# Attention reordered by a recalibrated plan with 12 probability slots; x halves reloaded on a signal of their own

### Which function is being tuned?

```python
def reference(x, Wq, Wk, Wv, Wo, W_base, b_base, W_router, lora_A, lora_B):
    xn = _layernorm(x)                                        # x: 2 x 2048 x 1024
    ...
    logits = jnp.einsum('bhqd,bhkd->bhqk', rope(q), rope(k)) * scale
    attn = jax.nn.softmax(jnp.where(causal, logits, lowest), axis=-1)
    out = jnp.einsum('bhqk,bhkd->bhqd', attn, v).transpose(0, 2, 1, 3).reshape(b, s, 1024)
    ...
    probs = softmax(xn @ W_router.T); topk_p, topk_i = top_k(probs, 2)   # gates w, normalised
    h = jnp.einsum('td,erd->ter', xn, lora_A)
    lora = jnp.einsum('ter,eor,te->to', h, lora_B, w) * 2.0
    return x + out @ Wo.T + (xn @ W_base.T + b_base) + lora
```

### Which lines change?

It does five things. The feed-forward part's halves of x are loaded again on a signal that TensorE gives after the last base product of their tile (`xt_used`), no longer on the end of its adapters (`acc_ok`). The probabilities get 12 slots (`NP`, addressed by `place`). The plan has new costs, separate times for when an engine is free and when its result is seen, separate costs for going into and out of the values, and another choice: values begin with two events in hand (`ENOUGH`) and work queued ahead for VectorE and ScalarE (`RESERVE`), and go on until these have been dry for `HUNGER`. Normalisation is four items in the plan instead of one. The output weights are loaded in the output stage instead of during attention, and the 37 KB per partition of `early` are free after the feed-forward part.

```diff
-NP = 8
+NP = 12
...
+def place(g, t):
+    return (NS * g + t) % NP
...
-    LOAD, SWITCH, DRAIN, WAKE, LEAD = 105, 88, 190, 50, 0.62
+    LOAD, ENTER, LEAVE, AFTER, DRAIN, WAKE, SEEN, LEAD = 105, 92, 145, 105, 148, 50, 50, 0.5
     LATENCY = {"sp": {"maxima": 2000, "load": 5000}}
+    TIMES = {"high": (173, 267), "take": (494, 597), "upper": (476, 597), "lower": (597, 678), "columns": (635, 717),
+             "invert": (190, 253), "rows": (645, 727), "norm": (605, 690)}
+    ENOUGH = 2
+    FIRST = {"max": -1000, "logits": 0}
+    RESERVE = {"max": 1000, "logits": 1600}
+    HUNGER = {"max": 1200, "logits": 1400}
...
+    def in_hand(self):
+        n, time = 0, self.now + self.ENTER
+        while n < self.ENOUGH and self.at["value"] + n < self.ends["value"]:
+            done = self.ready(self.needs("value", n))
+            if done is None or done > time:
+                break
+            g, e = self.event(n)
+            time += 1.667 * (BANK - q_from(sums_of(g).events[e][1]))
+            n += 1
+        return n
...
-        fed = {k: self.behind(k) for k in ("max", "logits")}
-        feed = [k for k in fed if k in can]
+        dry = {k: self.free[e] + sum(x[3][0] for x in self.queue[e]) for k, e in (("max", "dve"), ("logits", "act"))}
+        feed = [k for k in ("max", "logits") if k in can]
         if "value" in can:
-            full = fed["max"] >= 2 and fed["logits"] == RING
-            go_on = self.mode == "values" and all(fed[k] for k in feed)
-            if full or go_on or not feed:
+            start = self.in_hand() >= self.ENOUGH and all(dry[k] >= self.now + self.RESERVE[k] for k in feed)
+            go_on = self.values and all(dry[k] > self.now - self.HUNGER[k] for k in feed)
+            if start or go_on or not feed:
                 return "value"
-        return min(feed, key=fed.get) if feed else None
+        return min(feed, key=lambda k: dry[k] + self.FIRST[k]) if feed else None
...
-                self.post("dve", ("norm", g, c), 2350, [("value", g, e), ("take", g, c)])
-                self.post("act", ("upper", g, c), 600, [("norm", g, c)])
-                self.post("dve", ("lower", g, c), 690, [("upper", g, c)])
-                self.post("sp", ("store", g, c), 760, [("lower", g, c)])
+                self.post("dve", ("columns", g, c), self.TIMES["columns"], [("value", g, e)])
+                self.post("dve", ("invert", g, c), self.TIMES["invert"], [("columns", g, c)])
+                self.post("dve", ("rows", g, c), self.TIMES["rows"], [("invert", g, c)])
+                self.post("dve", ("norm", g, c), self.TIMES["norm"], [("rows", g, c), ("take", g, c)])
+                self.post("act", ("upper", g, c), self.TIMES["upper"], [("norm", g, c)])
+                self.post("dve", ("lower", g, c), self.TIMES["lower"], [("upper", g, c)])
+                self.post("sp", ("store", g, c), (760, 760), [("lower", g, c)])
...
-                    if g == 3 and c == CH - 1:
-                        for k in range(KT):
-                            sp.dma_start(early[:, k, 0:HID], wo[k * P:(k + 1) * P, :]).then_inc(wo_in[k], 16)
...
-            def normalise(g, c):
-                n = CH * g + c
+            def columns(g, c):
                 dve.wait_ge(v_ok, NE * g + sums_of(g).summed(sums_of(g).chunk_sums[c][-1]))
                 dve.transpose(sum_t[:], sum_ps[:]).then_inc(sum_t_ok, 1)
-                dve.wait_ge(sum_t_ok, n + 1)
+            def invert(g, c):
+                dve.wait_ge(sum_t_ok, CH * g + c + 1)
                 dve.reciprocal(recip_t[:], sum_t[:].rearrange("p (b k) -> p b k", k=HD)[:, :, 0]).then_inc(recip_ok, 1)
-                dve.wait_ge(recip_ok, 2 * n + 1)
+            def rows(g, c):
+                dve.wait_ge(recip_ok, CH * g + c + 1)
                 dve.transpose(sum_ps[:].rearrange("p (b k) -> p b k", k=HD),
-                              recip_t[:].unsqueeze(2).broadcast_to([P, BANK // HD, HD])).then_inc(recip_ok, 1)
-                dve.wait_ge(recip_ok, 2 * n + 2)
+                              recip_t[:].unsqueeze(2).broadcast_to([P, BANK // HD, HD])).then_inc(rows_ok, 1)
+            def normalise(g, c):
+                n = CH * g + c
+                dve.wait_ge(rows_ok, n + 1)
                 dve.wait_ge(o_left, n + 1)
                 dve.tensor_tensor(sum_ps[:], o_raw[:, c % 2, :], sum_ps[:], ALU.mult).then_inc(norm_ok, 1)
...
-                    wait_alone(sp, acc_ok, n - 1, waited)
+                    wait_alone(sp, xt_used, n - 1, waited)
...
-                    for b in (2, 1, 0):
+                    for b in range(3):
                         mm = base_pass(0, b, k)
-                mm.then_inc(ar_ok, 1)
+                        if k == KT - 1 and b == 0:
+                            mm.then_inc(ar_ok, 1)
+                mm.then_inc(xt_used, 1)
...
                     base_products(u, 0).then_inc(ar_ok, 1)
                     base_products(u, 1)
                     adapters(n - 1, 1 - u)
-                    base_products(u, 2)
-                    turn_gates(n)
-                if before(n, 1):
-                    turn_gates(0)
+                    base_products(u, 2).then_inc(xt_used, 1)
+                turn_gates(n)
...
+        wo_f = s.sb("wo_f", [P, KT, HID], F32)
...
+            for k in range(KT):
+                sp.dma_start(wo_f[:, k, :], wo[k * P:(k + 1) * P, :]).then_inc(wo_in[k], 16)
+                if k == 0:
+                    load_o(0, 0)
+            load_o(1, 1)
             for n in range(2):
-                load_o(n, n)
                 load_r(n, n)
...
-        attention(nc, q_s, k_s, v_s, ins["ident"], ins["masks"], ins["wo"], early, wo_in, o_s)
-        output(nc, early, wo_in, o_s, r_s, out.rearrange("b s d -> (b s) d"))
+    attention(nc, q_s, k_s, v_s, ins["ident"], ins["masks"], o_s)
+    output(nc, ins["wo"], o_s, r_s, out.rearrange("b s d -> (b s) d"))
```

More of the change, by code:

```diff
@@ L558, in __init__ @@
         self.now = self.last_start = 0.0
-        self.mode = "full"
+        self.values = False
         self.at = {"max": 0, "logits": 0, "value": 0}
@@ L562, in __init__ @@
         for c in range(CH):
-            self.post("sp", ("load", 0, c), 4060, [("load", 0, c - 1)] if c else [])
-            self.post("sp", ("load", 1, c), 4060, [("maxima", 0, c)])
+            self.post("sp", ("load", 0, c), (4060, 4060), [("load", 0, c - 1)] if c else [])
+            self.post("sp", ("load", 1, c), (4060, 4060), [("maxima", 0, c)])
         while any(self.at[k] < self.ends[k] for k in self.at):
@@ L578, in ready, with post @@
         return max([self.done[x] for x in needs] + [0.0]) if all(x in self.done for x in needs) else None
-    def post(self, engine, work, cost, needs):
-        self.blocked.append((engine, work, cost, needs))
+    def post(self, engine, work, times, needs):
+        self.blocked.append((engine, work, times, needs))
         self.unblock()
@@ L588, in unblock @@
             self.blocked.remove(item)
-            engine, work, cost, needs = item
+            engine, work, times, needs = item
             q = self.queue[engine]
-            q.append((self.ready(needs), len(self.done), work, cost))
+            q.append((self.ready(needs), len(self.done), work, times))
             q.sort(key=lambda x: x[0:2])
@@ L605, in serve, with needs @@
             start, e = min(starts)
-            _, _, work, cost = self.queue[e].pop(0)
-            self.free[e] = start + cost
+            _, _, work, (held, seen) = self.queue[e].pop(0)
+            self.free[e] = start + held
             self.orders[e].append(work)
-            self.finish(work, start + cost + self.LATENCY.get(e, {}).get(work[0], 0))
-    def needs(self, kind):
+            self.finish(work, start + seen - self.SEEN + self.LATENCY.get(e, {}).get(work[0], 0))
+    def needs(self, kind, ahead=0):
         if kind == "max":
@@ L625, in needs @@
             return ([("exp", *divmod(k - RING, NB))] if k >= RING else []) + ([("maxima", g, c)] if j == 0 else [])
-        g, e = self.event()
+        g, e = self.event(ahead)
         sums = sums_of(g)
@@ L635, in needs, with event @@
             [("lower", *chunk_before)] if t == sums.chunk_sums[c][0] and g + c else [])
[L637 to L646, removed]
+    def event(self, ahead=0):
+        k = self.at["value"] + ahead
+        g = min(k // NE, GROUPS - 1)
+        return g, k - NE * g
+    def in_hand(self):
[8 more added lines that the diff above has]
+        return n
     def choose(self):
@@ L658, in choose, with run @@
         can = {k for k, time in can.items() if time <= min(can.values()) + 20}
-        fed = {k: self.behind(k) for k in ("max", "logits")}
-        feed = [k for k in fed if k in can]
+        dry = {k: self.free[e] + sum(x[3][0] for x in self.queue[e]) for k, e in (("max", "dve"), ("logits", "act"))}
+        feed = [k for k in ("max", "logits") if k in can]
         if "value" in can:
-            full = fed["max"] >= 2 and fed["logits"] == RING
```

(115 more changed lines are left out.)

### What did one profiled run look like?

One profiled execution on the slowest core, in us unless ns is written; L12 is line 12 of the kernel. 1 busy time (PEld: TensorE's weight loads), 2 busy tenths in 40 slices (PEclk: granted clock), 3 DMA queues, 4 the chain that ended last, 5 costly groups with the idle time before them and its releaser, 6 DMA issues. The chain is left out here.

```text
span 3639.7 us, 52332 instructions
## 1 busy us (share of the span) xinstructions
PE 3496.9 (96%) x19312; PEld 2387.9 (66%) x19312; DVE 2066.7 (57%) x3963; ACT 1377.4 (38%) x2618; POOL 1953.9 (54%) x611
## 2 busy tenths in 40 slices
PE   8999998788888899999999999999999999998999
PEld 6888886788888555555555555555555555547887
DVE  5444443222222677777777777777777777732111
ACT  2111111000000246566666665666666566660000
POOL 1222111111111368898889889888988898870000
PEclk9999999899999789999999999999999999999999
DMA  7545554333333312212211220221122022005655
GB/s 253 161 157 164 166 164 143 111 124 130 115 127 121 90 36 65 63 62 65 71 36 42 65 65 13 71 65 40 38 65 65 21 62 65 19 13 184 200 187 173
DMA packets 294578, 352.49 MB, mean 97 GB/s; under 512 B 52864, under 2 KB 206976, under 8 KB 294272
## 3 DMA queue, kind: packets, MB, share of 16 engines
q1 hardware_dynamic: 294400, 350.14, 31.7%
HBM read 202.22 MB, written 146.80 MB: 96 GB/s over the span
## 5 line engine op out<-in xcount | busy, mean ns | idle before, releaser
L860 POOL TENSOR_TENSOR p_probs<-p_probs 128x2048 f32<-128x2048 f32 (+3 forms) x474 | 1753.3, 3705 | 308.3 <-ACT p_probs L889 255.7
L1042 DVE TENSOR_REDUCE p_mx<-p_sm 128x1 f32<-128x512 f32 (+3 forms) x2240 | 1383.7, 668 | 342.5 <-PE p_sm L944 202.5
L889 ACT ACTIVATE p_probs<-p_st 128x512 f32<-128x512 f32 (+1 forms) x2240 | 1171.3, 587 | 710.8 <-PE p_st L968 436.5
L944 PE MATMUL p_sm<-p_k_st,p_q_st 96*128 96x512 f32 x1536 | 634.5, 433 | 1.6 <-DVE p_mx L1042 0.6
L968 PE MATMUL p_st<-p_q_st,p_k_st 98*128 98x512 f32 x1536 | 596.9, 417 | 3.5 <-ACT p_probs L889 2.4
L985 PE MATMUL p_o<-p_probs,p_v_st 128*32 128x512 f32 (+3 forms) x5120 | 584.0, 539 | 0.0
L944 PEld LDWEIGHTS p_sm<-p_k_st,p_q_st 96*128 96x128 f32 x1536 | 289.1, 192 | 316.5 <-DVE p_mx L1042 212.0
L968 PEld LDWEIGHTS p_st<-p_q_st,p_k_st 98*128 98x128 f32 x1536 | 286.9, 192 | 120.7 <-ACT p_probs L889 79.7
L94 PE MATMUL p_acc<-p_wb_hi,p_xt_hi 128*128 128x384 f32 (+1 forms) x768 | 273.7, 356 | 79.4 <-DMA p_xt_lo<-xt_halves 58.0
L222 POOL TENSOR_TENSOR p_rot<-p_by_cos,p_by_sin 128x1280 f32<-128x1280 f32 x32 | 94.7, 2959 | 471.8 <-DVE p_by_sin L374 471.8
L1182 POOL TENSOR_TENSOR p_res<-p_x,p_bias 128x1024 f32<-128x1024 f32 x32 | 77.2, 2414 | 482.4 <-DMA rest_rows<-p_res 458.7
(11 more groups left out here) (94 smaller groups left out, 3827.4 us busy)
## 6 DMA issues: line engine op xcount, KB each, us to landing
p_q_st<-q_halves SPq DMA_DIRECT2D x192, 256.0 KB, 4.6
p_x<-in_L_attn_hidden_states SPq DMA_DIRECT2D x64, 512.0 KB, 6.0
xt_halves<-p_xt_hi SPq DMA_DIRECT2D x32, 512.0 KB, 5.1
xt_halves<-p_xt_lo SPq DMA_DIRECT2D x32, 512.0 KB, 5.7
q_halves<-p_f_hi SPq DMA_DIRECT2D x32, 512.0 KB, 3.3
q_halves<-p_f_lo SPq DMA_DIRECT2D x32, 512.0 KB, 4.1
p_xt_hi<-xt_halves SPq DMA_DIRECT2D x32, 512.0 KB, 4.1
p_xt_lo<-xt_halves SPq DMA_DIRECT2D x32, 512.0 KB, 5.4
```

What stands on the lines that cost most here:

```text
L860: pool.tensor_tensor(total, total, probs[:, t % NP, :, q0:BANK], ALU.add).then_inc(add_ok, 1)
L889: act.activation(out, src, ACT.Exp, scale=SM_SCALE).then_inc(p_ok, 1)
L944: mm = pe.matmul(sm[:, at, :], queries(h0), k_st[u][0:MROW, x * BANK:(x + 1) * BANK], start=True, stop=True)
L1042: dve.tensor_reduce(out, src, AX.X, ALU.max).then_inc(piece_used, 1)
```

### How long did it take before?

| | |
|---|---|
| time, median of three (range) | 3634.36 us (3634.18 to 3636.24) |
| profiled execution, its time and its span | 3641.6 us, 3639.7 us |
| busy over the span: PE, DVE, ACT, POOL | 96%, 57%, 38%, 54% |
| granted TensorE clock, mean | 0.978 |
| projection; feed-forward; attention; output (from the trace, about) | 650, 590, 2035, 365 us |
| POOL's adds of probabilities (L860) | x474, 1753.3 us busy, mean 3705 ns; 308.3 us idle before them |

### Did it help?

Change in run time: -4.4%.

The changed kernel takes 3475.27 us (median of 4; 3473.88 to 3479.7) against 3635.3 us: ratio 0.9562, 95% interval 0.9545 to 0.9579, that is 4.4% faster. Its profiled execution has a span of 3474.8 us, 164.9 us less: the profiled execution of the kernel before, at 3641.6 us, was one of its longer ones, so differences between these two traces come out some 5 us larger than those of the times. Cut at the same instructions (not quite where the table ahead of the prediction cuts), the spans divide as follows.

The account below looks back on a forecast made before the run. The prediction took TensorE to bound the feed-forward part and attention. Its terms for feed-forward, attention and output summed to 3634 - 70 - 75 + 15 = 3504 us, with a range of 3430 to 3575 us.

Parts of the forecast that it names:

- the wait: Feed-forward part: TensorE's 30 waits of 1.9 us each for the halves of x should go, 58 us less.
- what stood beside these waits in the feed-forward part: Feed-forward part: TensorE's granted clock of 0.96 costs some 20 us, about 12 counted; with the waits, minus 70 us.
- the turns in attention: Attention: 0.32 us a turn, some 24 turns instead of 40 in each of 16 groups; minus 75 us counted.
- what makes the turns fewer: Attention: two events in hand should leave some 24 turns a group instead of 40; 12 slots must buffer GpSimd's adds.
- the weights loaded in the output stage: Output: first product's gap of 12.5 us grows by some 4, 4 MB of weights take about 17 us; plus 15 us.
- The strongest way to a slower time: Attention: longer turns starve VectorE and GpSimd, 10 us more in every group, plus 160 us, 3739 us; slower had chance 0.04.

### Why was the prediction right, with one term too large and one too small?

The main cause of the measured 160 us has two halves. TensorE no longer waits for the halves of x in the feed-forward part: with the reload signal alone the kernel took 3551 us, 84 less. And in attention TensorE goes to the values and back 330 times instead of 572, at about a third of a microsecond each: 87 us less, of which some 6 us go back to waits, so that attention is 81 us shorter. Loading the output weights in the output stage takes 4.6 us back.

Right: the wait. The prediction took away 58 us in 30 waits, because on the new signal the transfer is asked for earlier. It is now asked for 14 us before its tile begins instead of 4 us before TensorE is ready for it, and none of these waits is left.

Too small: what stood beside these waits in the feed-forward part. The prediction put some 20 us on the granted clock of 0.96 and counted 12 of them, 70 us for the stage. The stage gave 86.2 us: 58 of recorded waits, some 20 of clock (0.04 of 157.5 us, or 9.3 tiles, is some 0.7 us a tile, in 30 tiles), and some 7 that the waits cost beyond their recorded length. From start to start the matmuls on both sides of the 30 waits are 66.1 us apart, the same 30 pairs in the changed kernel 0.8. One of them, first in the kernel before, then in the changed one:

```profile
801.24 0.27 PE L1243 MATMUL p_tp<-p_ident,p_hg 128*128 128x128 f32 x1
...
803.50 0.44 PE L94 MATMUL p_acc<-p_wb_hi,p_xt_hi 128*128 128x392 f32 x1 [1.99 <-DMA p_xt_lo<-xt_halves]
...
805.09 0.27 PE L1288 MATMUL p_tp<-p_ident,p_hg 128*128 128x128 f32 x1
805.11 0.43 PE L94 MATMUL p_acc<-p_wb_hi,p_xt_hi 128*128 128x392 f32 x1
```

Without the waits the clock stays at 1.00, so all of it should have been counted. In the kernel before, where every tile had such a wait, it was 0.91 from 803.5 to 823 us and 1.00 in the tile behind, to 842.5 us.

Right: the turns in attention. A turn is TensorE's way from the feed (row maxima and logits) to the values and back. The prediction gave it 0.32 us from five rows, and 24 turns in each of 16 groups instead of 40, 75 us in all. By the spacing of TensorE's matmuls a turn cost 0.34 us before and 0.32 after, and a group has 20.6 turns instead of 35.8, 15.1 less; attention is 80.9 us shorter. With 109 turns added to the changed kernel, and no work, attention took 28 us more, 0.26 us a turn. The Trainium skill states in "TensorEngine Tiling (Array Packing)", Key Properties, that a change of the tiling mode drains TensorE. The value events are four 32-column tiles and the feed uses 128 columns, and the trace agrees: the edges of a turn cost 323 to 395 ns in every kernel here. The feed also differs from the values in its number format, and no run tells the two apart.

Incomplete: what makes the turns fewer. The prediction put it on the rule of two events in hand, and gave the slots the part of a buffer for GpSimd. With the old rule alone put back the kernel took 3509 us, with 8 slots alone 3513, with the normalisation in one piece alone 3494, and with all three put back 3559, where attention is as long as before. With 8 slots it was ScalarE that waited, 215 us instead of 44 for slots that row sums still held, and TensorE behind it. TensorE's weight loads for row sums waited only 4.5 us for GpSimd in 1741 us of the changed kernel's attention, though GpSimd was busy for 363 of 400 us.

Too large: the weights loaded in the output stage. The prediction gave them 15 us: a gap before the first product longer by some 4, and 4 MB in 17 us at 250 GB/s, the highest rate of the page's slices, which it let hold TensorE up. The stage grew by 4.6 us. The gap is 13.9 us instead of 12.5, TensorE waited once more for weights, for 0.8 us, and the rest, some 2.4 us, is the granted clock: the first products start 0.43 us apart, at half the clock, until 3126.0 us, 9.0 us behind the first one, where in the kernel before it was 3.9 us until they start 0.23 apart. The size that failed is that of the overlap: from the first request for weights to the last landing it is 16.4 us, near the 17, but 7.4 us of that lie in the gap, and TensorE works through the rest as the weights come. The first request, and ScalarE's work on the last piece, which starts as that piece lands:

```profile
3109.64 0.34 SPq L1415 DMA_DIRECT2D p_wo_f<-in_wo  x1
...
3126.03 1.06 ACT L1431 ACTIVATE p_wo_hi<-p_wo_f 128x1024 fp32r<-128x1024 f32 x1 [0.27 <-DMA p_wo_f<-in_wo]
```

The rate was not the 250 GB/s either, since attention's halves came on the same queue in that time. The transfers moved up to 405 GB/s, in these windows of the changed kernel:

```profile
core 0: us, PE busy (x) PEld busy (x) DVE busy (x) ACT busy (x) POOL busy (x), PEclk, DMA share, GB/s
...
3116.00:3122.00 6.00, 4.16 (x9) 2.90 (x10) 2.50 (x3) 3.17 (x3) 0.00 (x0) 0.50 1.03 405
3122.00:3127.00 5.00, 5.00 (x15) 3.90 (x15) 4.83 (x4) 4.14 (x4) 0.00 (x0) 0.60 1.07 362
```

The rate of the busiest slice was what the kernel asked for, not what the queue can do. The Trainium skill's "DMA: Bandwidth & Descriptors", Specifications, gives 435 GB/s as the fabric's ceiling; the 405 GB/s of this window lie below it, and by it the 4 MB alone would have been some 10 us, an estimate.

The strongest way to a slower time, that longer turns starve VectorE and GpSimd, was put at 160 us; it cost TensorE 5.4 us: its waits between matmuls of the feed went from 105.8 to 111.2 us.

### What carries over to other kernels?

Release a buffer where its last reader ends, not at the next signal that happens to exist: one such edit took 84 us, and here the short waits cost the clock too (0.96 with a wait of 1.9 us in every tile, 1.00 without). Where an engine that is always busy alternates between two kinds of work, count the changes and their price from the spacing of starts; busy time doesn't show it. Longer turns need both a rule that waits for them and buffers that let the other engines run ahead: each undone alone lost 35 to 40 of the 81 us, the split of the normalisation 19, and new cost figures alone won nothing. A transfer that moves into the open costs what its overlap leaves: 16 us of loading cost 4.6.

### What did the runs show of the hardware that was not expected?

With several loads of 512 KB outstanding the transfers moved 362 to 405 GB/s, where no fortieth of the span shows more than 263. TensorE's granted clock was 0.50, the lower level of 1.2 GHz, from 3116 to 3122 us, where it started after a wait of 13.9 us and waited once more for 0.8, and 1.00 from 3127 us on.
